# Three row groups instead of two multiplied while x streams in, the joined group next, all experts last

**Trace summary.** One profiled execution on the slowest core, in us unless ns is written; L12 is line 12 of the kernel. 1 busy time (PEld: TensorE's weight loads), 2 busy tenths in 40 slices (PEclk: granted clock), 3 DMA queues, 4 the chain that ended last, 5 costly groups with the idle time before them and its releaser, 6 DMA issues.

```text
span 118.8 us, 2426 instructions; the slowest of 8 cores (116.8 to 118.8 us)
## 1 busy us (share of the span) xinstructions
PE 108.7 (92%) x777; PEld 97.1 (82%) x777; DVE 88.9 (75%) x160; ACT 60.4 (51%) x105; POOL 38.4 (32%) x73
## 2 busy tenths in 40 slices
PE   3996899992999989999999999999999999999980
PEld 1334799981999989899999899989898899887870
DVE  1437899997997557996796799699995572665892
ACT  4047998899993999765879303620530011101200
POOL 5175667888598208203060500004100200010000
PEclk9999999999999999999999999999999999999999
DMA  1999996939598999999700000000000002000101
GB/s 50 254 214 244 359 244 237 325 64 321 164 183 258 357 312 175 348 334 377 320 18 6 0 0 0 3 6 0 0 0 0 0 6 88 0 0 3 47 0 44
DMA packets 6061, 15.92 MB, mean 134 GB/s; under 512 B 1048, under 2 KB 1560, under 8 KB 6048
## 3 DMA queue, kind: packets, MB, share of 16 engines
q1 hardware_dynamic: 6048, 15.76, 44.1%
HBM read 15.23 MB, written 0.52 MB: 133 GB/s over the span
## 4 chain that ended last, share of the span: by engine, by line
PE 33%; DMA 21%; ACT 15%; issue 12%; DVE 9%; POOL 5%; SPq 2%; DVEq 0%; ACTq 0%; POOLq 0%
DMA adj_in<-adj_shared 14%; PE bank L939 13%; ACT x_in L482 7%; DMA adj_in<-adj_late 7%; PE bank L877 5%; PE bank L879 4%; PE bank L878 4%; ACT adj_hi L473 4%; PE bank L936 2%; DVE adj_lo L626 2%; ACT w_hi L501 2%; POOL rstd L416 1%; SPq L358 1%; PE bank L881 1%; PE bank L882 1%
## 5 line engine op out<-in xcount | busy, mean ns | idle before, releaser
L877 PE MATMUL bank<-xn_hi,adj_hi 128*128 128x258 f32 x128 | 37.1, 290 | 4.7 <-DVE xn_lo L612 4.6
L879 PE MATMUL bank<-xn_hi,adj_lo 128*128 128x258 f32 x128 | 36.1, 282 | 0.0
L878 PE MATMUL bank<-xn_lo,adj_hi 128*128 128x256 f32 x128 | 35.9, 281 | 0.0
L877 PEld LDWEIGHTS bank<-xn_hi,adj_hi 128*128 128x128 f32 x128 | 24.1, 189 | 6.5 <-issue 6.2
L881 PE MATMUL bank<-xn_hi,mask 128*128 128x258 f32 x96 | 27.1, 283 | 0.0
L882 PE MATMUL bank<-xn_lo,mask 128*128 128x256 f32 x96 | 27.0, 281 | 0.0
L473 ACT ACTIVATE adj_hi<-adj_in 128x1024 fp32r<-128x1024 f32 (+1 forms) x19 | 17.4, 917 | 14.9 <-DMA adj_in<-adj_shared 7.2
L878 PEld LDWEIGHTS bank<-xn_lo,adj_hi 128*128 128x128 f32 x128 | 24.2, 189 | 0.3
L879 PEld LDWEIGHTS bank<-xn_hi,adj_lo 128*128 128x128 f32 x128 | 24.2, 189 | 0.0
L626 DVE TENSOR_TENSOR adj_lo<-adj_in,adj_hi 128x1024 fp32r<-128x1024 f32 (+1 forms) x19 | 21.1, 1108 | 2.2 <-ACT adj_hi L473 2.1
L882 PEld LDWEIGHTS bank<-xn_lo,mask 128*128 128x128 f32 x96 | 18.1, 189 | 0.0
(11 more groups left out here) (85 smaller groups left out, 134.4 us busy)
## 6 DMA issues: line engine op xcount, KB each, us to landing
adj_in<-adj_late SPq DMA_DIRECT2D x8, 512.0 KB, 11.5
x_in<-x_all SPq DMA_DIRECT2D x5, 512.0 KB, 5.1
adj_in<-adj_shared SPq DMA_DIRECT2D x5, 512.0 KB, 6.9
x_in<-w_exp SPq DMA_DIRECT2D x4, 512.0 KB, 13.3
x_in<-x_all SPq DMA_DIRECT2D x6, 256.0 KB, 7.1
adj_in<-adj_shared SPq DMA_DIRECT2D x6, 256.0 KB, 7.7
x<-x_own SPq DMA_DIRECT2D x1, 512.0 KB, 11.2
out<-x SPq DMA_DIRECT2D x4, 128.0 KB, 2.0
```

The lines of the kernel that those rows point to most:

```text
L877: nc.tensor.matmul(agg[g][:, 0:DX], a_hi, x_hi, start=start, stop=False)
L878: nc.tensor.matmul(agg[g][:, 0:D], a_hi, x_lo, start=False, stop=False)
L879: mm = nc.tensor.matmul(agg[g][:, 0:DX], a_lo, x_hi, start=False, stop=stop)
```

**Old kernel.**

| | before |
|---|---|
| time, median of 3 runs | 120.07 us (119.89 to 120.7) |
| the profiled execution's own time | 120.3 us |
| its span (slowest core, 5) | 118.8 us |
| spans of the eight cores | 116.8 to 118.8 us |
| TensorE busy (PE) | 108.7 us, 92% |
| VectorE busy (DVE) | 88.9 us, 75% |
| ScalarE busy (ACT) | 60.4 us, 51% |
| GpSimd busy (POOL) | 38.4 us, 32% |
| read from HBM | 15.23 MB |

**Reference program.**

```python
# x (4096, 256); adj (4096, 4096), about 99.9% zeros, stored dense; E = 8 experts of 256 x 256
mask = adj > 0
head = mask / max(sqrt(sum(mask, -1)), 1e-12)
inc = adj + head
x = x + (inc @ layernorm(x)) / sum(inc, -1)

y = layernorm(x)
gates = softmax(y @ W_gate + b_gate)
adapted = gates - sigmoid(y @ W_thr + b_thr) * 0.25
weights = where(adapted >= 0, adapted, 0)
weights = weights / sum(weights)            # a sum of 0 is taken as 1
x = x + einsum('etf,te->tf', y @ W_exp + b_exp, weights)
```

**Patch.** The streaming phase has 16 chunks of two blocks and multiplies three groups in it; the joined group follows alone; all 16 experts come behind it, with six PSUM banks in turn. The ring of split adj tiles stays at 24 units of 128 columns (it was counted in 256 before), that of arriving shared tiles becomes four chunks, and the four joined tiles have a place of their own, loaded during the first half of the stream. The order of the engines' work is now written out:

```diff
-X_BLOCKS = [2] * 6 + [4] * 5
-SHARED = 2
-BATCHES = ((0, 1), (2,), (3,))
-EXPERTS_AT = (26, 29, 30, 35, 36, 44, 46, 47, 63, 65, 67, 70, 72, 73, 74, 74)
-SPLIT_AT = (-1, -1, 10, 13)
-JOIN_AT = (21, 34)
+SHARED = 3
+CHUNK = 2
+CHUNKS = J // CHUNK
+RING = 24
+ADJ_RING = 4
+X_RING = 8
+BATCHES = (tuple(range(SHARED)), (JOINED,))
+TILE_LOAD_AT = (1, 3, 5, 7)
+OWN_LOAD_AT = 10
+W_LOAD_AT = (13, 15)
+SIGNS_AT = (2, 4, 6, 7)
+COUNT_JOINED_AT = 7
+BOUND_JOINED_AT = 9
+INVERSE_JOINED_AT = 11
+DIAG_AT = 10
+SPREAD_AT = 9
+SCALE_MASK_AT = (11, 11, 13, 14)
+JOIN_AT = (12, 12, 14, 15)
+TURN_AT = (24, 28)
...
 # ScalarE, behind the stream
+            w_high(0)
+            w_high(1)
+            high(CHUNKS)
+            pair_rows()
+            w_high(2)
+            high(CHUNKS + 1)
+            w_high(3)
+            high(CHUNKS + 2)
+            high(CHUNKS + 3)
+            for g in BATCHES[0]:
+                turn_high(g)
...
 # VectorE
+            for k in range(CHUNKS):
+                masks(k)
+                low(k)
+                if k + 2 < CHUNKS:
+                    statistics_x(k + 2)
+                low_x(k)
+                if k == BOUND_JOINED_AT:
+                    bound_joined_count()
+                if k == DIAG_AT:
+                    diagonal()
...
+            w_low(0)
+            w_low(1)
+            low(CHUNKS)
+            w_low(2)
+            low(CHUNKS + 1)
+            bound_counts()
+            counts()
+            w_low(3)
+            low(CHUNKS + 2)
+            degrees()
+            inverse_degrees()
+            add_first(0)
+            add_first(1)
+            add_masked(0)
+            add_first(2)
+            statistics(0)
+            add_masked(1)
+            variance(0)
+            low(CHUNKS + 3)
+            statistics(1)
+            add_masked(2)
+            variance(1)
+            statistics(2)
+            normalise(0)
+            variance(2)
+            normalise(1)
+            turn_low(0)
+            normalise(2)
+            turn_low(1)
+            turn_low(2)
+            inverse_degree_joined()
+            add_joined()
...
 # TensorE
+            for k in range(CHUNKS):
+                pe.wait_ge(mask_ready, k + 1)
+                pe.wait_ge(adj_lo_ready, k + 1)
+                pe.wait_ge(xn_lo_ready, k + 1)
+                for t in range(CHUNK):
+                    for g in range(SHARED):
+                        multiply_tile(k, k * CHUNK + t, (t * SHARED + g) * P, g)
+                if k == COUNT_JOINED_AT:
+                    pe.wait_ge(const_step, CONSTS - 1)
+                    count_signs()
+                if k == SPREAD_AT:
+                    spread()
+            for j in range(J):
+                i, n = divmod(j, TILE_BLOCKS)
+                if n == 0:
+                    pe.wait_ge(adj_lo_ready, CHUNKS + i + 1)
+                multiply_tile(CHUNKS + i, j, n * P, JOINED)
+                if j in TURN_AT:
...
+                    turn(TURN_AT.index(j))
+            for g in range(len(TURN_AT), SHARED):
+                turn(g)
+            for n in range(len(EXPERTS)):
+                experts(n)
+                if n == 0:
+                    gates(0)
+                if n == 2:
+                    turn(JOINED)
+                if n == 4:
+                    gates(1)
```

More of the change, by code:

```diff
@@ new lines, with place, steps_over @@
+JOINED = SHARED
+CHUNK = 2
+CHUNKS = J // CHUNK
+WIDTH = CHUNK * SHARED * P
+TILE = 1024
+TILE_BLOCKS = TILE // P
+TILES = J // TILE_BLOCKS
+SIZE = [WIDTH] * CHUNKS + [TILE] * TILES
+STEPS = len(SIZE)
+FIRST_UNIT = [sum(SIZE[:s]) // P for s in range(STEPS + 1)]
+RING = 24
+ADJ_RING = 4
+X_RING = 8
+def place(s):
+    first = FIRST_UNIT[s] % RING * P
+    assert first + SIZE[s] <= RING * P
+    return slice(first, first + SIZE[s])
+def steps_over(s):
+    return min(n for n in range(s + 1) if FIRST_UNIT[n] >= FIRST_UNIT[s + 1] - RING)
@@ L118 @@
+BATCHES = (tuple(range(SHARED)), (JOINED,))
+EXPERTS = [(g, q) for batch in BATCHES for q in range(PAIRS) for g in batch]
+LAST = len(EXPERTS) - 1
+TILE_LOAD_AT = (1, 3, 5, 7)
+OTHERS_LOAD_AT = 6
+OWN_LOAD_AT = 10
[8 more added lines that the diff above has]
+JOIN_AT = (12, 12, 14, 15)
+GATE_HIGH_AT = 8
+GATE_LOW_AT = 8
+B_HIGH_AT = 9
+B_LOW_AT = 12
 WARM_UP = 24
+TURN_AT = (24, 28)
@@ L152, in build_program @@
         scratch = sb("scratch", [P, J * P], BF16)
+        idle_in = scratch[:, 0:512]
         signs = scratch
         mask_scaled = scratch[:, :].bitcast(F32)
-        b_in = sb("b_in", [P, PAIR * D])
+        work = sb("work", [P, SHARED, D])
+        b_in = work[:, :, :].rearrange("p g d -> p (g d)")[:, 0:PAIR * D]
+        rows = b_in.rearrange("p (q i) -> p q i", q=PAIRS)
         b_parts = sb("b_parts", [P, PAIR * D], F32R)
-        rows = sb("rows", [P, PAIRS, P])
         b_rows = sb("b_rows", [P, PAIRS, P], F32R)
@@ L203, in build_program @@
         bank = [ctx.enter_context(nc.psum_tensor(f"bank{k}", [P, 512], F32)) for k in range(8)]
-        agg = [bank[0], bank[2], bank[4], bank[0]]
+        agg = [bank[0], bank[2], bank[4], bank[6]]
         agg_m = [bank[1], bank[3], bank[5]]
[L207 to L219, removed]
+        idle_out = bank[7][:, :]
+        sign_sum = bank[7][:, 0:ONES]
+        inv_spread = bank[7][:, P:2 * P]
+        turned = [bank[k][:, 0:D] for k in (7, 0, 1, 7)]
+        gate_out = [bank[3][:, 0:SHARED * 2 * NGP], bank[7][:, D:D + 2 * NGP]]
+        FFN_BANKS = (2, 4, 5, 0, 1, 3)
+        LAST_BANK = 6
+        x_landed = [sem(f"x_landed{k}") for k in range(CHUNKS)]
+        adj_landed = [sem(f"adj_landed{s}") for s in range(STEPS)]
         w_landed = [sem(f"w_landed{q}") for q in range(W_QUARTERS)]
@@ L284, in build_program, with blocks_of @@
         combined = sem("combined")
-        finished = sem("finished")
-        CONSTS = 6
+        CONSTS = 7
         DEV_STEPS = 4
-        def dev_steps(k):
-            return DEV_STEPS * k
+        def blocks_of(k):
+            return slice(k * CHUNK, (k + 1) * CHUNK)
         def arrived(s):
[L294 to L301, removed]
@@ L303, in chunks_to_free @@
-        def chunks_to_free(end):
-            return min(n for n in range(X_CHUNKS + 1) if FIRST_UNIT[n] >= end - X_RING)
-        def x_chunk(k):
[L308 to L318, removed]
@@ L320, in blocks_of, with x_landing @@
-        def blocks_of(k):
-            first, blocks, _ = STEPS[k]
-            return slice(first, first + blocks)
+            return adj_in[:, s % ADJ_RING, :] if s < CHUNKS else adj_tile[:, s - CHUNKS, :]
+        def x_landing(k):
+            return x_in[:, k % X_RING, :]
+        def x_chunk(k):
+            return x_landing(k).rearrange("p (d t) -> p t d", t=ROW_PAIR)
         def groups_of(b):
             return slice(BATCHES[b][0], BATCHES[b][-1] + 1)
-        def last_step(b):
-            return max(s for s, (_, _, groups) in enumerate(STEPS) if groups[0] in BATCHES[b])
@@ L346, in _, with load_adj, load_tile, load_w @@
         def _(sp):
[L347 to L352, removed]
-            def load_x(k):
[L355 to L358, removed]
+            def load_x(k):
+                if k >= X_RING:
+                    sp.wait_ge(xn_lo_ready, k - X_RING + 1)
+                sp.dma_start(x_landing(k), x_all[:, k, :]).then_inc(x_landed[k], 16)
+            def load_adj(k):
+                if k >= ADJ_RING:
+                    sp.wait_ge(adj_lo_ready, k - ADJ_RING + 1)
+                    sp.wait_ge(mask_ready, k - ADJ_RING + 1)
+                sp.dma_start(arrived(k), adj_shared[:, k, :]).then_inc(adj_landed[k], 16)
+            def load_tile(i):
+                sp.dma_start(arrived(CHUNKS + i), adj_joined[:, i, :]).then_inc(adj_landed[CHUNKS + i], 16)
+            def load_w(q):
+                sp.wait_ge(xn_lo_ready, CHUNKS - X_RING + 2 * q + 2)
+                sp.dma_start(w_place(q), w_quarter(w_exp, q)).then_inc(w_landed[q], 16)
             load_x(0)
-            for k in range(X_CHUNKS):
-                if k + 1 < X_CHUNKS:
+            for k in range(CHUNKS):
+                if k + 1 < CHUNKS:
                     load_x(k + 1)
-                first, blocks, _ = STEPS[k]
-                load_adj(k, adj_shared[:, first * SHARED * P:(first + blocks) * SHARED * P])
-                if k == OTHERS_AFTER:
+                load_adj(k)
+                if k in TILE_LOAD_AT:
+                    load_tile(TILE_LOAD_AT.index(k))
+                if k in W_LOAD_AT:
+                    load_w(W_LOAD_AT.index(k))
+                if k == OTHERS_LOAD_AT:
                     sp.wait_ge(b_zeroed, 1)
@@ L430, in _, with b_low @@
-            nc.gpsimd.memset(rows[:, :, :], 0.0).then_inc(b_rows_step, 1)
-            for i, row in enumerate((0, B_LOW)):
-                pool.wait_ge(b_rows_step, i + 1)
-                nc.gpsimd.affine_select(out=rows[:, :, :], in_=rows[:, :, :], compare_op=ALU.not_equal, fill=1.0, base=-row,
```

(247 more changed lines are left out.)

498 lines of the change are left out of this document (134 added, 364 removed).

**Estimate beforehand.** TensorE was taken to bound the kernel, with at most 4.6 us to win back. New waits of about 9 to 10.5 us against 4.6 before meant four to six us more: 124 us forecast, range 118.5 to 128.

**Outcome.** Run time went up by 2.0%.

| | before | after |
|---|---|---|
| time, median of 4 runs | 120.16 us | 123.01 us |
| ratio, 95% interval | | 1.0204 [1.0125, 1.0284] |
| spans of the eight cores, profiled execution | 116.8 to 118.8 us | 120.1 to 121.8 us |
| TensorE: first tile begins (median of cores) | 11.1 us | 11.75 us |
| first tile to the end of the last matmul (median of cores) | 103.4 us | 105.55 us |

The kernel became 2% slower. The two last lines are read from the timeline of TensorE on every core: it begins 0.65 us later, and from there it needs 2.15 us more for the same matmuls. The tail behind the last matmul is 3.4 us before and 3.1 after (medians).

What follows compares the result with a forecast made beforehand.

Steps and rivals of the forecast that it cites:

- The waits of the stream vanish: While x streams: two-block chunks give TensorE 30 matmuls, so early chunks stall it about 1 us instead of 4.6.
- the 4.6 us that the prediction read: TensorE's total wait once streaming has begun, before the change; the most that the change could win back.
- About 5 us of wait at the end of the stream: After round 9: VectorE needs 30.7 us, about 33 at 93%, against TensorE's 27.8, so TensorE waits about 5 us.
- 2.7 us lost ahead of the last joined tile and 1.7 ahead of the first transpose: Joined group: last low half behind some eleven drain operations loses 2.7 us; first transpose behind five more loses 1.7.
- 9 to 10.5 us of new waits: All new TensorE waits together, about 9 to 10.5 us against 4.6 before: four to six us more.
- The way to the other side: VectorE packs without gaps, running ahead at the border: about 2 us of waits, about 117 us; over 1% faster 0.2.

**Why the time came out where it was forecast, on other terms.**

**The main cause.** The change is slower because VectorE's work between the end of the stream and the first expert now lies on TensorE's path, with no other work there for TensorE. With 3.8 us of that work left out (half of the weights' low parts, and the mask's part of the aggregate) this stage (end of the stream to the end of the joined group, the fourth, which is multiplied alone) fell from 17.3 to 12.9 us on a typical core, and the kernel from 1.0204 [1.0125, 1.0284] to 0.986 [0.9785, 0.9934] of the time before. Of the 4.4 us, about 3 are waits for VectorE's chain, and 1.4 the clock: with the waits filled by idle matmuls the granted clock stayed at 1.00 and the stage took 15.85 us (in the kernel's time, 1.0147 [1.0083, 1.021] of before, only 0.6% of that shows, within the intervals). In the kernel before, the experts and the tiles of the later groups lay around the drains, and TensorE waited in the stream instead.

Against this stands what the stream gave back. From the first tile to the last matmul TensorE waited 2.5 us before and 3.2 us after (medians of the cores), and its time at half clock cost 1.7 us before and 3.4 us after. (The last two are an estimate: the share of the clock that was not granted, summed over windows of half a microsecond.) So the waits alone nearly balance, and in this balance the second fall of the clock, behind the waits for VectorE, makes most of the difference.

**The waits of the stream vanish: right on most cores.** It was said that the early chunks would stall TensorE by 1 us instead of 4.6. On the slowest core after, nothing stalls it between the first tile and the end of the stream, and 30 matmuls a chunk cover VectorE's round; two other cores kept 0.3 and 1.7 us. But there was less to win than the 4.6 us that the prediction read: 0.98 us of them lay ahead of the first tile, where the wait became longer, and a typical core had 2.1 us in the stream.

**About 5 us of wait at the end of the stream: mis-sized, this is the step that failed.** It measured 0.71 us. VectorE's work from its last six rounds of the stream to the first joined tile was priced at 30.7 us by adding mean durations, and at 33 with 93% of busy time, against 27.8 us of TensorE. By the starts in the timeline of the slowest core the same operations took 27.1 us, and 28.5 with VectorE's idle time; TensorE took 29.0, but had begun 1 us earlier. The six rounds took 14.5 us instead of 17.2: successive operations overlap by some 0.08 us, so that a round of four operations takes 2.5 us from mask to mask and not 2.9, and the last two rounds, which have no statistic, were priced with one. The lines of such a round, up to the start of the next operation:

```profile
57.66 0.56 DVE L512 TENSOR_SCALAR mask<-adj_in 128x768 fp32r<-128x768 f32 x1
58.13 0.95 DVE L518 TENSOR_TENSOR adj_lo<-adj_in,adj_hi 128x768 fp32r<-128x768 f32 x1
59.00 0.69 DVE L501 BATCH_NORM_STATS2 stats<-x_in 128x6 f32<-128x512 f32 x1
59.60 0.68 DVE L505 TENSOR_TENSOR xn_lo<-x_in,xn_hi 128x512 fp32r<-128x512 f32 x1
60.19 1.22 DVE L544 SCALAR_TENSOR_TENSOR scratch<-adj_tile,bank 128x1024 f32<-128x1024 f32 x1
```

From 57 to 70 us VectorE was busy 13.00 of 13 us, not 93%. The chain was the right one: from the spread of the inverse root to the first joined tile VectorE runs without a gap, 22.0 us against TensorE's 21.5. The Trainium skill, page "Perfetto Trace Analysis", section "Optimizing Scalar/DVE Operations", says that a profiled operation's duration holds a part that overlaps with the next one; this trace agrees (mask, low half, statistic and low half: 2.5 us by their starts, 2.9 by their durations).

**2.7 us lost ahead of the last joined tile and 1.7 ahead of the first transpose: right in place, too large.** They measured 1.44 and 1.07 us.

**"9 to 10.5 us of new waits": 3.2 measured.** What made up for the difference was not foreseen: the granted clock. Behind the two waits it was 0.5 for some 3.3 us on six cores and 6.8 on core 0, so that matmuls started 0.21 us apart instead of 0.12; on core 3 it did not fall. The Trainium skill, page "TensorE: Matmul & The Clock Gate", section "HAM oscillation — how this bites in real kernels", says that pauses between bursts of matmuls make the next burst start at the lower of two clocks, and that half of the throttled time is lost; this trace agrees on that effect (0.52 from 85 to 91 us, 29 matmuls in 6 us; about 1.4 us lost of 3.3 at half clock). The page's pauses are longer waits, for DMA; here 1.44 and 1.07 us stood ahead of the fall.

**The start was not foreseen either.** The first chunk now brings three groups' tiles, 384 KB instead of 256; the first tile begins at 11.75 instead of 11.1 us, and the idle time behind the warm-up grew from 1.5 to 2.7 us (medians). That the larger chunk is the reason was not tried. On seven of eight cores 3.3 us of the first tiles ran at half clock (on five of eight such a stretch was in the stream before). With a warm-up long enough to keep the clock full there on all cores the kernel measured 1.0171 [1.0086, 1.0256] of before, no gain clear of the noise. In its profiled execution TensorE waited for x inside the stream on four cores instead; that this is what ate the gain is not shown.

**The way to the other side.** It was said that VectorE might pack its operations without gaps, that only about 2 us of waits would remain, and that the kernel would then take about 117 us. The packing came true and 3.2 us of waits remained, but the time did not follow, because the clock and the smaller gain in the stream stood in no term.

So the direction and the place held. That 123.0 us lies near the 124 forecast is luck: waits priced 6 to 7 us too high stand against a clock and a later start that were left out and a gain in the stream that was taken too large.

**What to carry to other kernels.**

When work that used to lie between other tiles is gathered at one seam, write down for each engine what it must do between the last instruction ahead of the seam and the first behind it; the longest of these lists is what the seam costs, even where the engine's total is unchanged (VectorE 88.9 us before, 88.2 after). Price a run of back-to-back operations by the distance of their starts in a timeline, not by adding mean durations. Waits on TensorE can cost more than their length (here 2.5 us in two waits, and about 1.4 us more by the clock behind them), so read the granted clock of the stretch after a wait before its length is taken as its price.

**What the runs showed of the hardware.**

The clock fell although TensorE was never idle for longer than 1.5 us there: 1.44 us, three matmuls, 1.07 us, and then a granted clock of 0.5, the lower of its two levels (1.2 of 2.4 GHz). It is not certain to fall: on one core of eight the same two waits (1.46 and 1.08 us) left it at 1.00. In the kernel before, a single wait of 2.24 to 2.26 us in the stream was followed by half clock on three cores, and on core 5 one of 2.25 us was not.

GpSimd's inverse roots of three counts took 3.03 us with the change, and 0.86 us where VectorE's weight split beside them was left out:

```profile
75.16 3.03 POOL L376 TENSOR_TENSOR inv_norm<-count_least,minus_half 128x3 f32<-128x3 f32 x1 [10.87 <-DVE count_least L564]
```

```profile
74.68 0.86 POOL L376 TENSOR_TENSOR inv_norm<-count_least,minus_half 128x3 f32<-128x3 f32 x1 [9.74 <-DVE count_least L564]
```

In the first, two VectorE passes over 128x1024 ran from 75.12 to 77.47 us, and the instruction ended 0.7 us after them; in the second VectorE was idle beside it for 0.34 us. That such passes hold GpSimd up is a reading of these two placements (3.03 or 3.04 us on all eight cores in the first); it was not tried by itself.
